# First attention of a fused block: row maxima read from two PSUM places, one of two banks and one of one

**Profile.** How to read it: one execution, slowest core, us unless ns; L and a number is a source line. 1 busy time by engine, 2 the same in 40 slices (tenths; PEclk the granted TensorE clock), 3 DMA queues, 4 the chain that set the end, 5 groups by cost and what they waited for, 6 DMA issues and landing times. The chain is left out here.

```text
span 1567.7 us, 33069 instructions; the slowest of 8 cores (1523.9 to 1567.7 us)
## 1 busy us (share of the span) xinstructions
PE 1393.0 (89%) x9919; PEld 832.1 (53%) x9919; DVE 1191.5 (76%) x2220; ACT 978.6 (62%) x1983; POOL 435.9 (28%) x456
## 2 busy tenths in 40 slices
PE   7999977488989999999998898269999999999948
PEld 5777755034434433333333444258888888886512
DVE  5777756579989998887756455169988999999844
ACT  2555555046656666777765344039999999999630
POOL 6787611700010000000000332523433443441112
PEclk9999998569999999999999799579999999999969
DMA  6000029963330000000000000000000000000000
GB/s 85 10 3 2 2 68 189 168 118 50 98 86 2 2 2 1 2 1 2 2 2 1 16 7 13 20 2 1 1 1 1 1 1 1 1 1 1 0 1 11
DMA packets 42467, 38.27 MB, mean 24 GB/s; under 512 B 32786, under 2 KB 37779, under 8 KB 42164
## 3 DMA queue, kind: packets, MB, share of 16 engines
q1 hardware_dynamic: 39722, 29.26, 9.7%
q0 software_dynamic: 2288, 6.44, 1.9%
q10 hardware_dynamic: 288, 0.46, 0.1%
HBM read 22.92 MB, written 13.22 MB: 23 GB/s over the span
## 5 line engine op out<-in xcount | busy, mean ns | idle before, releaser
L1008 DVE TENSOR_REDUCE t_mx<-t_ps 128x1 f32<-128x454 f32 (+1 forms) x721 | 421.1, 629 | 86.6 <-PE t_ps L808 66.5
L1132 ACT ACTIVATE rows<-t_ps 128x832 f32<-128x832 f32 (+7 forms) x550 | 335.2, 655 | 157.1 <-PE t_ps L827 148.3
L1616 DVE TENSOR_REDUCE nmx_all<-c_ps 128x1 f32<-128x912 f32 (+3 forms) x416 | 379.8, 974 | 31.6 <-PE c_ps L1535 30.2
L1704 ACT ACTIVATE c_ps<-c_ps,nmx_all 128x912 f32<-128x912 f32 (+3 forms) x416 | 372.4, 901 | 34.4 <-DVE nmx_all L1616 33.0
L1535 PE MATMUL c_ps<-c_stackq,c_stackk 128*128 128x456 f32 (+2 forms) x1456 | 361.3, 388 | 11.3 <-DVE c_stackk L1609 7.1
L1535 PEld LDWEIGHTS c_ps<-c_stackq,c_stackk 128*128 128x128 f32 (+1 forms) x1456 | 254.4, 189 | 83.9 <-issue 61.3
L808 PE MATMUL t_ps<-Ks,Qs 96*128 96x454 bf16 (+1 forms) x700 | 252.8, 374 | 37.1 <-DVE t_mx L1008 20.6
L827 PE MATMUL t_ps<-Qs,Ks 99*128 99x416 bf16 (+7 forms) x1100 | 230.3, 293 | 9.4 <-ACT rows L1132 6.0
L839 PE MATMUL t_ps<-rows,V 128*17 128x416 f32 (+6 forms) x2200 | 192.9, 421 | 0.6 <-ACT rows L1132 0.3
L808 PEld LDWEIGHTS t_ps<-Ks,Qs 96*128 96x128 bf16 x700 | 65.6, 98 | 174.3 <-issue 158.1
L827 PEld LDWEIGHTS t_ps<-Qs,Ks 99*128 99x128 bf16 (+1 forms) x1100 | 98.6, 101 | 111.1 <-issue 65.7
(11 more groups left out here) (247 smaller groups left out, 1665.4 us busy)
## 6 DMA issues: line engine op xcount, KB each, us to landing
Ks<-k_parts SPq DMA_DIRECT2D x18, 396.0 KB, 23.2
k_parts<-XH SPq DMA_DIRECT2D x9, 288.0 KB
h_rows<-rows SPq DMA_DIRECT2D x2, 896.0 KB
v_rows<-V SPq DMA_DIRECT2D x2, 850.0 KB, 40.3
h_rows<-rows SPq DMA_DIRECT2D x2, 768.0 KB
XH<-in_w_qk SPq DMA_DIRECT2D x1, 1536.0 KB
Qs<-q_parts SPq DMA_DIRECT2D x6, 208.0 KB, 7.4
XH<-in_x SPq DMA_DIRECT2D x3, 351.0 KB, 6.3
```

Source lines behind the costliest of these rows:

```text
L1008: dve.tensor_reduce(mx[:, t % 2, h, k:k + 1], pb[:, 5 + n % RING, 0:min(KU, N - k * KU)], AX.X, ALU.max, negate=True).then_inc(mu_free, 1)
L1132: act.activation(prob[0:m, s % 2, 2 * pair:2 * pair + 2, 0:w], scored[:, :, 0:w], ACT.Exp).then_inc(p_full, 1)
L1616: dve.tensor_reduce(nmx_all[0:w, G, n:n + 1], block_of(w, n % UT), AX.XY if len(places(n % UT)) == 2 else AX.X, ALU.max, negate=True).then ...
L1704: act.activation(scores, scores, ACT.Exp, bias=nmx_all[0:w, G, n:n + 1], accum_out=es_all[0:w, G, n:n + 1]).then_inc(exp_done, 1)
```

**Starting point.**

| what | value |
|---|---|
| time, median of 3 | 1562.71 us |
| profiled execution, its own time | 1569.24 us |
| its span, slowest core (7) | 1567.7 us |
| spans of the eight cores | 1523.9 to 1567.7 us |
| TensorE matmul busy | 1393.0 us (89%) |
| VectorE busy | 1191.5 us (76%) |
| ScalarE busy | 978.6 us (62%) |
| piece maxima (L1008) | 721, mean 629 ns, 279.1 to 807.1 us |
| piece matmuls (L808) | 700, mean 374 ns |

**Reference program.**

```python
h = x + attn(layernorm(x))
# attn: q, k, v = split(x @ W_qkv.T + b_qkv)           4 heads of 16
#       a = softmax(q @ k.T * 16 ** -0.5, axis=-1)     N x N for each head
#       out = (a @ v) @ W_proj.T + b_proj
```

**Patch.** The ring has two places: one of two banks (5 and 6) and one of one bank (7). An item that falls to the first place holds two pieces, filled by two matmuls with one signal at the end, and reduced by one VectorE instruction to two maxima; an item in the second holds one piece. The last piece of a head is 454 keys wide as well (it overlaps the one before it; it was 444). The five small steps follow the first five items of the next tile, in place of the first five pieces.

```diff
-RING = 3
+RING = 2
-        UNITS = G0 * NU
+        PIECES = G0 * NU
+        BANK, ROOM = (5, 7), (2, 1)
+        key_at = lambda k: min(k * KU, N - KU)
         for t in range(QT):
-            for j in range(units_of(t)):
-                if t and j == min(ROWS_AFTER, units_of(t) - 1):
-                    ITEMS.append(("rows", t - 1, 0))
-                ITEMS.append(("unit", t, j))
+            j, turned = 0, t == 0
+            while j < pieces_of(t):
+                if not turned and j >= min(ROWS_AFTER, pieces_of(t) - 2):
+                    ITEMS.append(("rows", t - 1, 0, 1))
+                    turned = True
+                n = min(ROOM[len(ITEMS) % RING], pieces_of(t) - j)
+                ITEMS.append(("unit", t, j, n))
+                j += n
...
                 def item(n):
                     wait(pe, mu_free, n - RING + 1)
-                    bank = 5 + n % RING
+                    bank = BANK[n % RING]
...
-                        pe.matmul(pb[:, bank, 0:k1 - k0], Qs[0:ROWS, h, t * P:(t + 1) * P], K[0:ROWS, h, k0:k1],
-                                  start=True, stop=True).then_inc(mu_full, 1)
+                        for i in range(pieces):
+                            h, k = divmod(j + i, NU)
+                            k0, k1 = key_at(k), key_at(k) + KU
...
+                                last = pe.matmul(pb[:, bank + i, 0:KU], Qs[0:ROWS, h, t * P:(t + 1) * P], K[0:ROWS, h, k0:k1],
+                                                 start=True, stop=True)
+                        last.then_inc(mu_full, 1)
...
-                        dve.tensor_reduce(mx[:, t % 2, h, k:k + 1], pb[:, 5 + n % RING, 0:min(KU, N - k * KU)],
+                        of = mx[:, t % 2].rearrange("p h k -> p (h k)")[:, j:j + pieces]
+                        dve.tensor_reduce(of, pb[:, BANK[n % RING]:BANK[n % RING] + pieces, 0:KU] if pieces > 1 else pb[:, BANK[n % RING], 0:KU],
                                           AX.X, ALU.max, negate=True).then_inc(mu_free, 1)
-                        if t and j < 5:
-                            maxima_step(t - 1, j)
+                        if j == 0:
+                            steps = 0
+                        if t and steps < 5:
+                            maxima_step(t - 1, steps)
+                            steps += 1
```

More of the change, by code:

```diff
@@ L571, in phase_t @@
         list_of = [p for p, n in enumerate(TILES) for _ in range(n)]
-        UNITS = G0 * NU
+        PIECES = G0 * NU
+        BANK, ROOM = (5, 7), (2, 1)
         ITEMS = []
-        units_of = lambda t: NU if t in LEFT else UNITS
+        pieces_of = lambda t: NU if t in LEFT else PIECES
+        key_at = lambda k: min(k * KU, N - KU)
         for t in range(QT):
-            for j in range(units_of(t)):
-                if t and j == min(ROWS_AFTER, units_of(t) - 1):
-                    ITEMS.append(("rows", t - 1, 0))
-                ITEMS.append(("unit", t, j))
-        ITEMS.append(("rows", QT - 1, 0))
-        at = {item: n for n, item in enumerate(ITEMS)}
+            j, turned = 0, t == 0
[6 more added lines that the diff above has]
+                j += n
+        ITEMS.append(("rows", QT - 1, 0, 1))
+        rows_at = {t: n for n, (kind, t, _, _) in enumerate(ITEMS) if kind == "rows"}
+        last_unit = {t: n for n, (kind, t, _, _) in enumerate(ITEMS) if kind == "unit"}
         SPREAD = 16 * len(PARTS)
-        ready = lambda c: at["rows", (CH_[c][2] + CH_[c][3] - 1) // P, 0] + 1
+        ready = lambda c: rows_at[(CH_[c][2] + CH_[c][3] - 1) // P] + 1
         begun = [sum(CH_[i][3] for i in range(c)) * NT for c in range(nchunk + 1)]
@@ L786, in item @@
                 def item(n):
-                    kind, t, j = ITEMS[n]
+                    kind, t, j, pieces = ITEMS[n]
                     wait(pe, mu_free, n - RING + 1)
-                    bank = 5 + n % RING
+                    bank = BANK[n % RING]
                     if kind == "unit":
-                        p, h, k = list_of[t], j // NU, j % NU
-                        k0, k1 = k * KU, min((k + 1) * KU, N)
+                        p = list_of[t]
                         if j == 0 and t * P == col0[p]:
@@ L799, in item @@
                         K = Ks[:, SLOT[p] if SLOT[p] is not None else SLOT[0]]
[L800 to L807, removed]
-                        pe.matmul(pb[:, bank, 0:k1 - k0], Qs[0:ROWS, h, t * P:(t + 1) * P], K[0:ROWS, h, k0:k1],
-                                  start=True, stop=True).then_inc(mu_full, 1)
+                        for i in range(pieces):
+                            h, k = divmod(j + i, NU)
+                            k0, k1 = key_at(k), key_at(k) + KU
+                            if t in LEFT:
+                                for h in range(G0):
+                                    last = pe.matmul(pb[LEFT_ROWS * h:LEFT_ROWS * (h + 1), bank + i, 0:KU],
+                                                     Qs[0:ROWS, h, t * P:t * P + LEFT_ROWS], K[0:ROWS, h, k0:k1],
+                                                     start=True, stop=True, tile_position=(0, LEFT_ROWS * h))
+                            else:
+                                last = pe.matmul(pb[:, bank + i, 0:KU], Qs[0:ROWS, h, t * P:(t + 1) * P], K[0:ROWS, h, k0:k1],
+                                                 start=True, stop=True)
+                        last.then_inc(mu_full, 1)
                     else:
@@ L863, in sums @@
                     pe.wait_ge(mu_free, len(ITEMS) + c - RING + 1)
-                    pe.matmul(pb[:, 5 + (len(ITEMS) + c) % RING, 0:w], later["wp"][:, C:C + P], O[:, col:col + w],
+                    pe.matmul(pb[:, BANK[(len(ITEMS) + c) % RING], 0:w], later["wp"][:, C:C + P], O[:, col:col + w],
                               start=True, stop=True).then_inc(mu_full, 1)
@@ L982, in maxima_step @@
                     else:
-                        dve.wait_ge(mu_free, at["unit", t, units_of(t) - 1] + 1)
+                        dve.wait_ge(mu_free, last_unit[t] + 1)
                         wait(dve, n_ready, t - 1)
@@ L996, in maxima_step @@
                         dve.tensor_tensor(parts[:, :, 2], b, parts[:, :, 1], ALU.subtract).then_inc(n_ready, 1)
-                for n, (kind, t, j) in enumerate(ITEMS):
+                steps = 0
+                for n, (kind, t, j, pieces) in enumerate(ITEMS):
                     if n in rest_at:
@@ L1006, in _ @@
                             dve.wait_ge(n_own, (t - 1) * 4)
-                        h, k = divmod(j, NU)
-                        dve.tensor_reduce(mx[:, t % 2, h, k:k + 1], pb[:, 5 + n % RING, 0:min(KU, N - k * KU)],
+                        of = mx[:, t % 2].rearrange("p h k -> p (h k)")[:, j:j + pieces]
+                        dve.tensor_reduce(of, pb[:, BANK[n % RING]:BANK[n % RING] + pieces, 0:KU] if pieces > 1 else pb[:, BANK[n % RING], 0:KU],
                                           AX.X, ALU.max, negate=True).then_inc(mu_free, 1)
-                        if t and j < 5:
-                            maxima_step(t - 1, j)
+                        if j == 0:
+                            steps = 0
+                        if t and steps < 5:
+                            maxima_step(t - 1, steps)
+                            steps += 1
                     else:
                         if t == QT - 1:
-                            for step in range(5):
-                                maxima_step(t, step)
+                            steps = 0
+                        while steps < 5:
+                            maxima_step(t, steps)
+                            steps += 1
                         dve.wait_ge(mu_full, n + 1)
@@ L1018, in _ @@
                         dve.tensor_copy(Qs[M0:M0 + 3, :, t * P:t * P + each],
-                                        pb[M0:M0 + 3, 5 + n % RING, 0:G0 * each].rearrange("p (h n) -> p h n", h=G0)).then_inc(mu_free, 1)
+                                        pb[M0:M0 + 3, BANK[n % RING], 0:G0 * each].rearrange("p (h n) -> p h n", h=G0)).then_inc(mu_free, 1)
                 for c, (_, _, col, w) in enumerate(CH_):
@@ L1024, in _ @@
                         dve.wait_ge(mu_free, len(ITEMS) + c - 1)
-                    own.link(dve.reciprocal(inv[c % 2][:, 0:w], pb[:, 5 + (len(ITEMS) + c) % RING, 0:w]))
+                    own.link(dve.reciprocal(inv[c % 2][:, 0:w], pb[:, BANK[(len(ITEMS) + c) % RING], 0:w]))
                     dve.tensor_tensor(O[:, col:col + w], O[:, col:col + w], inv[c % 2][:, 0:w], ALU.mult).then_inc(mu_free, 1)
```

**Forecast.** VectorE was taken as the limit for some 60% of the first attention (about 279 to 810 us). Sum: 1562.7 - 10 (pairs) + 4 (coarser ring) = about 1557 us, range 1543 to 1580; faster 0.52, within 0.2% 0.15, slower 0.33.

**Outcome.** The edit cost 3.0% of the run time.

The kernel takes 1610.1 us (median of 4, 1606.46 to 1614.42) against 1562.6 us before (median of 4): ratio 1.0303, 95% interval 1.0269 to 1.0337. It is 47.5 us slower. Medians are over all runs of a kernel, while ratios and their intervals leave out the slow executions, in which one half of the cores ran long at a lower clock. The profiled execution took 1606.46 us, its slowest core (1) spans 1604.8 us.

A forecast was written before the change was run, and what follows sets the result against it.

The forecast's parts named there:

- the later rows item: In the first attention, the late rows item gets one item of lead, forecast to be enough; no time charged.
- VectorE sets the pace in the middle: First attention, 480 to 560 us: VectorE, busy 78.0 of 80 us, is the limit; taken for some 60% of the stage.
- The pair saves a start: First attention's maxima: two pieces in one instruction save 0.076 us a pair, 17 us of VectorE, minus 10 us on the path.
- In the interleaved part ... I charge 1 us more in all: First attention, where value matmuls sit between fills: the coarser two-place ring costs 1 us more in all.
- The low-clock term: At 280 to 318 us, 1.2 GHz: plus 0.4 us for each three pieces, about 12 times, plus 5 us, part behind transfers.
- The stated way to slower: First attention: value or score groups delay refills, VectorE idles 0.15 us more than saved, 200 groups, plus 25 us, 1588; slower 0.33.

**Why the prediction was wrong.**

**It forecast 1557 us, a little faster; the kernel took 1610.1 us, ratio 1.0303.** The main cause is the ring: two places, one of two banks, in place of three. With three single banks put back into the changed kernel and nothing else altered, it took 1573.2 us, ratio 1.0054, and the stage from first to last exponential took the median core 531.6 us, where the changed kernel took 568.6 and the kernel before 529.4. The other parts of the change (the later rows item and small steps, the wider last piece) can hold the half per cent that is left.

**VectorE sets the pace in the middle: right for the kernel before.** It was busy 78.0 of 80 us there, and about 240 extra VectorE instructions (0.19 us each between the maxima) cost that kernel 1.15% and stretched its 1.69 us for three pieces to 1.81. In the changed kernel it no longer held: VectorE was busy 70.3 of 80 us, and the same extra instructions left its cycle of 1.90 us for three pieces unchanged in the middle of the stage; the whole time still grew by 0.6%, at a place that was not located.

**The pair saves a start: right, and near in size.** I took 0.076 us a pair, 17 us of VectorE work, 10 us on the path. With the pair's place read by two single instructions the cycle was 1.96 us in place of 1.90, so a pair saves 0.06 us; the time rose from 1610.1 to 1624.8 us, 13 us by the ratios, so on the path the saving was worth slightly more than forecast. The Trainium skill, "VectorE: DVE Perf Modes", section on the TRN2 errata, gives a VectorE instruction that reads PSUM 120 cycles at 0.96 GHz beside its elements, by which each saved start would be worth 125 ns, an estimate; here it was 60 ns, and the measurement decides.

**"In the interleaved part ... I charge 1 us more in all": this is the step that failed.** This was the price of the two-place ring at the full clock. At the low clock I had set a pair's fill and hand-over against the one reduction that it hides behind; at the full clock the 1 us was named without that comparison. The trace shows it: 0.15 us from the end of the pair's reading to TensorE's first matmul, 0.55 us for two matmuls (their ends are modelled), 0.10 us to the start of the next reading, 0.80 us in all. With two places one reduction runs meanwhile, and that of a single piece adds only 0.54 us: VectorE idled 0.26 us in each cycle of three pieces. Gap and saving together make 1.90 us against 1.69, 0.21 us more. A tile has 28 pieces, 9.3 cycles; 25 tiles make 233 cycles and 49 us if each went so. Between first and last exponential the eight cores lost 32 to 51 us, 39 the median core: the cycle did not set the pace everywhere. Two plain single banks gave 2.12 us a cycle and 1638.8 us, so what matters is the number and size of places, not the pair.

**The low-clock term was too small.** I allowed 0.4 us for three pieces, 5 us in all; between 280 and 300 us, at 1.2 GHz, the cycle went from 1.61 to 2.28 us, 0.67 us, which over the 12 groups counted would be 8 us (an estimate). I also left out that a waiting TensorE meets the low clock for longer. On core 0 the granted clock was 0.75 from 320 to 400 us and 0.85 from 400 to 480, where it had been 1.00; in the second of these stretches TensorE's matmul busy time had fallen from 79.5 to 73.7 of 80 us. Core 0 lost 51 us; core 7, at 0.88 and 0.90 where it had been 0.88 and 0.96, lost 32. That the clock makes up the difference is argued from the rows, not shown by a run.

**The stated way to slower came in its result, not in its reason.** It said that with two places each group of value or score matmuls delays the refill, so that VectorE idles 0.15 us more for each three pieces than it saves; some 200 groups, 25 us, 1588 us (0.15 x 200 is 30, so 1593). VectorE did idle, 0.21 us net for three pieces, but not because such a group stood in the way: the refill began 0.15 us after the reading's end with a group of value matmuls before it as without one, and where none was under way TensorE itself waited 0.51 us for VectorE. The turn alone was too long for one single piece. This way deserved the larger chance: the saving on offer was 13 us as measured, and the loss was several times that.

**What to carry to other kernels.**

A ring needs its turn covered: from the end of a reading, the free signal, all the fills of that place and the full signal have to fit into the reductions of the other places. Add them up with the measured hand-over before trading places for size; with one other place, its read must be longer than the turn, so the smallest place decides. Here the pair's turn of 0.80 us met a single reading worth 0.54 us. Three even places covered it and two uneven ones did not, though the banks were the same three; two even ones did worse still (2.12 us for three pieces, 1638.8 us).

**What the runs showed of the hardware.**

- One VectorE maximum over two banks (908 f32 columns in PSUM) lasts 1.10 us and the next starts 1.02 us after it began; one of 454 columns lasts 0.62 us, and the next starts 0.54 to 0.57 us after it began.
- A VectorE cast of 128x4 elements in SBUF took 10.23 us beside a GpSimd memset of 10.65 us (it takes 0.16 to 0.17 us elsewhere), and a maximum queued behind it showed 10.16 us. Maxima from PSUM ran during such a memset as long as no such cast stood before them: before the change, on core 0, two took 1.22 us from 303.47, in a memset that began at 302.18. So did the cast of the turned rows from PSUM (0.70 us, core 6 of the changed kernel, at 311.21 in a memset from 309.93). The Trainium skill, "Perfetto Trace Analysis", section "Optimizing Scalar/DVE Operations", says that the two engines share an SBUF read port which a two-port VectorE operation holds alone. The trace agrees so far that the cast from SBUF did not end until the memset had (315.76 and 315.72 us); here GpSimd went first and VectorE waited, and no run shows which port it was.
- Matmuls modelled at 0.35 us each hide their waits in the busy time: before the change TensorE showed 79.2 of 80 us busy while pieces came at VectorE's pace, and VectorE's unbroken run of maxima told which engine was the limit.
